# Second feed-forward layer: the remainder chunk's high and low part stacked in TensorE's rows

## The chip, the cores and the metric

The kernel runs on one core of one Trainium2 chip. The metric is the device time of one execution in microseconds (us); of the kernel before there are three timed executions, and one that the profiler recorded.

The core has five engines: TensorE (PE; its weight loads are shown as an engine of their own, PEld), VectorE (DVE), ScalarE (ACT), GpSimd (POOL) and SyncE (SP), which here issues the transfers. Engines wait for one another through semaphores.

## What is computed

The reference is one attention block and one two-layer transformer over `x` of 2 x 2048 tokens with 256 features. What matters here is the feed-forward part of each of the two layers (`HID` = 682):

```python
h = shift_token(x)
h = (h - mu) / jnp.sqrt(var + 1e-05) * lg + lb
h = h @ w1 + b1
a, g = jnp.split(h, 2, axis=-1)
h = a * jax.nn.gelu(g, approximate=False)
x = x + h @ w2 + b2
```

After the second layer the result is normalised, added to the input of this part and stored.

## The kernel before

All work is written out by hand, engine by engine; the order on each engine is the order of the code, and only semaphores tie the engines together. After the first block come, twice, an attention stage over blocks of 128 tokens and a feed-forward stage over groups of 4 x 128 = 512 tokens (8 groups per layer).

In the feed-forward stages the hidden features are cut into `FC` = 6 chunks: five of 128 columns and a sixth of `REST` = 42 (682 - 640). Below, layers are counted 0 and 1, chunks j = 0 to 5, and j = 5 is the remainder chunk. For each chunk PE forms the two halves a and g (`up`, lines 1890 to 1908), ACT takes the gelu of g (line 1296), DVE forms act_full = (a + b1) * gelu (line 2603), ACT rounds it to act_hi (line 1300), and DVE forms act_lo = act_full - act_hi (line 2608). Then PE multiplies the chunk with its rows of w2 and adds it up in the banks 4 and 5 (`down`, lines 1910 to 1923).

Every factor is kept as a high and a low part in a shorter format, and a product A x W is formed as three products: hi x hi, hi x lo, lo x hi. In `down` the act part is the stationary operand (128 tokens are its columns) and w2 the moving one (256 columns), for each of the group's four token tiles. So a chunk is 12 products; for j = 5 they use 42 of the array's rows.

PE's order in a group of index k (lines 1928 to 1944) is up(k, 0), down(k-1, 4), up(k, 1), down(k-1, 5), up(k, 2), down(k, 0), up(k, 3), then the transposes of the next group's normalised input, down(k, 1), up(k, 4), down(k, 2), up(k, 5), down(k, 3). After the last group of a layer, down(k, 4) and down(k, 5) follow. `down` waits for act_lo of its chunk; down(k, 0) waits until DVE has added the previous group's result to x (line 2586). In layer 1 DVE, ACT and POOL do the closing normalisation of the previous group as well.

act_hi and act_lo have three buffers each, chunk j uses j mod 3. The weights are loaded by SP at the start of each layer (lines 553 to 559) and split into high and low parts by DVE just ahead of the first group (w2 in lines 2562 to 2567).

In `up` the remainder chunk's columns of a and g already stand in one stationary operand of 64 + 42 = 106 columns (`REST_A` = 64).

Of the kernel before, what the change touches and what calls it, by code (L numbers as in the profile page):

```python
# [7 lines left out]
ALU = mybir.AluOpType  # L8
# [7 lines left out]
DC = D // P  # L16
# [3 lines left out]
NG = NB // GB  # L20
# [21 lines left out]
HID = 682  # L42
FC = 6
FW = 128
FULL = (FC - 1) * FW
REST = HID - FULL
REST_A = 64
# [5 lines left out]
def fw(j):  # L53
    return min(FW, HID - j * FW)


SHARE = 3 * INNER // (NG // 2)
SPLITS = 4 + NG // 2


def hs_slot(t):
# [4 lines left out]
def build(nc, x0, Wq, bq, Wk, bk, Wv, bv, Wo, bo, Wg, bg, Wc, bc, Ws, bs,  # L66
          wqkv, q_scale, k_scale, wo, ln_g, ln_b, w1, b1, w2, b2, rope_base, out):
    with ExitStack() as ctx:
# [37 lines left out]
        w2_hi = place("w2_hi", [P, FC, D], F32R)  # L106
        w2_lo = place("w2_lo", [P, FC, D], F32R)
# [33 lines left out]
        act_full = place("act_full", [P, 2, GT])  # L141
# [3 lines left out]
        act_hi = place("act_hi", [P, 3, GT], F32R)  # L145
        act_lo = place("act_lo", [P, 3, GT], F32R)
# [217 lines left out]
        raw_ffn = sem("raw_ffn")  # L364
        split_hi = sem("split_hi")
# [52 lines left out]
        act_lo_ready = sem("act_lo_ready")  # L418
# [37 lines left out]
        def _(sp):  # L456
# [87 lines left out]
            for lay in range(DEPTH):  # L544
                end_phase(sp, 3 + 2 * lay)

                sp.dma_start(ln_gb[:, 0], col(ln_g[lay])).then_inc(ffn_loaded, 16)
                sp.dma_start(ln_gb[:, 1], col(ln_b[lay])).then_inc(ffn_loaded, 16)
                for i in range(2):
                    sp.dma_start(b1_sb[0:FW, i, 0:FC - 1], b1[lay][i * HID:i * HID + (FC - 1) * FW].rearrange("(c p) -> p c", p=FW)).then_inc(ffn_loaded, 16)  # L550
                    sp.dma_start(b1_sb[0:fw(FC - 1), i, FC - 1:FC], b1[lay][i * HID + (FC - 1) * FW:(i + 1) * HID].rearrange("(c p) -> p c", c=1)).then_inc(ffn_loaded, 16)
                sp.dma_start(b2_sb[:], b2[lay].rearrange("(o n) -> o n", o=1).broadcast_to([P, D])).then_inc(ffn_loaded, 16)

                w1_in = w1[lay].rearrange("(c p) n -> p c n", p=P)
                for to, first, n in ((0, 0, FULL), (FULL, HID, FULL), (2 * FULL, HID + FULL, REST), (2 * FULL + REST_A, FULL, REST)):
                    sp.dma_start(raw[:, 0:2, to:to + n], w1_in[:, :, first:first + n]).then_inc(raw_ffn, 16)
                raw_w2 = raw[:, 2, :].rearrange("p (c n) -> p c n", n=D)
                sp.dma_start(raw_w2[0:FW, 0:FC - 1], w2[lay][0:(FC - 1) * FW, :].rearrange("(c p) n -> p c n", p=FW)).then_inc(raw_ffn, 16)
                sp.dma_start(raw_w2[0:fw(FC - 1), FC - 1], w2[lay][(FC - 1) * FW:HID, :]).then_inc(raw_ffn, 16)

                for first, last in ((0, GB), (GB, NB)):
                    with sp.Fori(first, last) as t:

                        sp.wait_ge(x_attn, 1 + lay * NB + t + 1)
                        shift_down(hs_ffn, t + t // BPB, x_sb[:, bass.ds(t, 1), P:D], 1, hs_ffn_moved)
                    if first == 0:
                        sp.wait_ge(hs_ffn_moved, 48 * (NB * lay + GB))
                        settle(sp)
                sp.wait_ge(hs_ffn_moved, 48 * NB * (lay + 1))
                settle(sp)  # L570
                sp.wait_ge(raw_ffn, 96 * (lay + 1))
                settle(sp)
                sp.wait_ge(ffn_split, 4 * (lay + 1))
                settle(sp)

                if lay + 1 < DEPTH:
                    sp.dma_start(wo_sb[:], wo[lay + 1].rearrange("(c p) n -> p c n", p=P)).then_inc(wo_loaded, 16)
                    sp.dma_start(raw[:, 0:2], wqkv[lay + 1].rearrange("(c p) n -> p c n", p=P)).then_inc(raw_attn, 16)
                    load_rope_operands(lay + 1)
                    arrive(sp)  # L580
                    with sp.Fori(0, NG) as g:
                        sp.wait_ge(x_ffn, 1 + (lay * NG + g + 1) * 2)
                        shift_down(hs_attn, g * GB + g // GPB, x_sb[:, bass.ds(g * GB, GB), P:D], GB, hs_attn_moved)
                    sp.wait_ge(hs_attn_moved, 48 * NG * (lay + 1))
                    settle(sp)
                    sp.wait_ge(raw_attn, 16 * (lay + 2))
                    settle(sp)
                    sp.wait_ge(small_loaded, 64 * (lay + 2))
                    settle(sp)
                    await_phase(sp, 4 + 2 * lay)  # L590
# [736 lines left out]
        def _(pe):  # L1327
# [288 lines left out]
            for lay in range(DEPTH):  # L1616
# [293 lines left out]
                def down(k, j):  # L1910

                    w = fw(j)
                    pe.wait_ge(act_lo_ready, FC * k + j + 1)
                    if j == 0:

                        pe.wait_ge(x_ffn, 1 + 2 * k)
                    for i in range(GB):
                        to = bank[:, 4 + i // 2, (i % 2) * D:(i % 2 + 1) * D]
                        tok = slice(i * P, (i + 1) * P)
                        pe.matmul(to, act_hi[0:w, j % 3, tok], w2_hi[0:w, j], start=(j == 0 and i % 2 == 0), stop=False, skip_group_check=True)  # L1920
                        pe.matmul(to, act_hi[0:w, j % 3, tok], w2_lo[0:w, j], start=False, stop=False, skip_group_check=True)
                        mm = pe.matmul(to, act_lo[0:w, j % 3, tok], w2_hi[0:w, j], start=False, stop=(j == FC - 1), skip_group_check=True)  # L1922
                    mm.then_inc(w2_used, 1)

                n0 = lay * (NG + 1)
# [31 lines left out]
        def _(dve):  # L1957
# [301 lines left out]
            for lay in range(DEPTH):  # L2259
# [266 lines left out]

                n0 = lay * (NG + 1)
                raw_w2 = raw[:, 2, :].rearrange("p (c n) -> p c n", n=D)
                W2_PARTS = ((slice(0, FW), slice(0, FC - 1)), (slice(0, fw(FC - 1)), slice(FC - 1, FC)))

                def first_apply():

# [16 lines left out]
                dve.wait_ge(hs_ffn_moved, 48 * (NB * lay + GB))  # L2549
                settle(dve)  # L2550
                norm_stats(n0, 0)
                dve.wait_ge(raw_ffn, 96 * (lay + 1))
                for c in range(DC):
                    dve.tensor_copy(w1_hi[:, c], raw[:, c, 0:W1C]).then_inc(split_hi, 1)
                first_apply()
# [3 lines left out]
                step(NB + 3, 1)  # L2559
                dve.wait_ge(ffn_loaded, 16 * 7 * (lay + 1))  # L2560
                norm_full(n0)
                for p, c in W2_PARTS:
                    dve.tensor_copy(w2_hi[p, c], raw_w2[p, c]).then_inc(split_hi, 1)
                dve.wait_ge(split_hi, SPLITS * lay + DC + 4)
                settle(dve)
                for p, c in W2_PARTS:
                    dve.tensor_tensor(w2_lo[p, c], raw_w2[p, c], w2_hi[p, c], ALU.subtract).then_inc(ffn_split, 1)
# [20 lines left out]
                def group(u, i, first, before):  # L2588
                    g = u * 2 + i
                    k = lay * NG + g  # L2590
                    n = n0 + g + 1
                    for j in range(FC):
                        w = fw(j)

                        if j < FC - 1:
                            dve.wait_ge(a_ps, (FC - 1) * k + j + 1)
                            a = bank[0:w, 2 + j % 2]
                        else:
                            a = bank[REST_A:REST_A + REST, j % 2]
                        dve.wait_ge(g_ready, FC * k + j + 1)  # L2600
                        if j >= 2 or not first:
                            dve.wait_ge(act_lo_ready, FC * k + j - 1)
                        dve.scalar_tensor_tensor(out=act_full[0:w, j % 2], in0=a, scalar=b1_sb[0:w, 0, j:j + 1],  # L2603
                                                 in1=gelu_sb[0:w, j % 2], op0=ALU.add, op1=ALU.mult).then_inc(act_ready, 1)
                        dve.wait_ge(act_hi_ready, FC * k + j + 1)
                        if j >= 3 or not first:
                            dve.wait_ge(w2_used, FC * k + j - 2)
                        dve.tensor_tensor(act_lo[0:w, j % 3], act_full[0:w, j % 2], act_hi[0:w, j % 3], ALU.subtract).then_inc(act_lo_ready, 1)  # L2608
                        if j == 0:
                            if first:  # L2610
                                dve.wait_ge(hs_ffn_moved, 48 * NB * (lay + 1))
                            norm_stats(n, (g + 1) % NG)
                        if j == 1:
                            if not first:
                                add_up(k - 1, g - 1)
                        if j == 2 and before:
                            last_moments(g - 1, 1 - i)
                        if j == 3:
                            norm_full(n)
                    if i == 1 and lay + 1 < DEPTH:  # L2620

                        dve.wait_ge(split_hi, SPLITS * lay + DC + 4 + u + 1)
                        dve.tensor_tensor(wqkv_lo[:, :, bass.ds(u * SHARE, SHARE)], raw[:, 0:2, bass.ds(u * SHARE, SHARE)],
                                          wqkv_hi[:, :, bass.ds(u * SHARE, SHARE)], ALU.subtract)

# [51 lines left out]
```

## Time and profile before

| | us |
|---|---|
| median of three runs | 1626.11 |
| lowest, highest | 1626.02, 1630.84 |
| profiled execution | 1626.5 |
| its span, first to last instruction | 1624.8 |
| PE busy in the span | 1522.8 |
| DVE busy | 1164.7 |
| ACT busy | 1008.3 |
| POOL busy | 703.6 |

Busy times of different engines lie beside one another and don't add up to the span. A matmul's duration in the trace includes time in which the next one is already running, so spacing, the distance between the starts of two products, tells what a product costs. The feed-forward stage of layer 0 lies from about 735 to 940 us, that of layer 1 from about 1402 to 1612 us.

### The profile page before, as it was taken

To read this page: it belongs to the slowest core of one execution; us is meant where nothing else is said; L and a number is where in the kernel's file an instruction comes from. 1 tells how busy PE (TensorE), PEld (TensorE's weight loads), DVE (VectorE), ACT (ScalarE), POOL (GpSimd) and SP (SyncE) were. 2 spreads that over 40 slices of the span, in tenths; PEclk is the share of its full clock that TensorE was granted. 3 is DMA by queue.
4 is the path that set the end of the run, shared out by engine and by line. 5 is a ranking of instruction groups with operands and counts; after the bars stand their busy time and mean duration, and the time that the engine had idled before them with its cause. 6 is when DMAs were issued, how large, how long until landed. Compare 5 with 4: busy or idle time off the path is not lost.

```text
span 1624.8 us, 34995 instructions
## 1 busy us (share of the span) xinstructions
PE 1522.8 (94%) x9948; PEld 1225.1 (75%) x9948; DVE 1164.7 (72%) x3484; ACT 1008.3 (62%) x2562; POOL 703.6 (43%) x781
## 2 busy tenths in 40 slices
PE   8999992899999999988999959999999999799996
PEld 8658781688878888867888847778788777588885
DVE  6564586688888888876656558888888888666664
ACT  4222575577777777764544537777777778345553
POOL 3013155555555555523222245555555554243442
PEclk8799996899999999999999979999999999899998
DMA  5000423100000000002000020000000000100101
GB/s 173 1 1 2 144 93 103 56 7 6 5 5 5 5 5 5 5 8 80 14 14 6 13 62 5 6 5 5 5 5 5 5 5 5 32 27 27 52 26 52
DMA packets 57498, 43.92 MB, mean 27 GB/s; under 512 B 13206, under 2 KB 55378, under 8 KB 57426
## 3 DMA queue, kind: packets, MB, share of 16 engines
q1 hardware_dynamic: 57426, 43.05, 8.7%
q8 instruction: 34, 0.56, 0.1%
q14 instruction: 38, 0.31, 0.1%
HBM read 26.24 MB, written 8.39 MB: 21 GB/s over the span
## 4 chain that ended last, share of the span: by engine, by line
PE 79%; DVE 7%; ACT 4%; issue 4%; POOL 2%; DVEq 1%; ACTq 1%; DMA 0%; POOLq 0%; PEldq 0%; SPq 0%
PE bank L1754 8%; PE bank L1840 8%; PE bank L1808 7%; PE bank L1767 7%; PE bank L1682 6%; PE bank L1683 5%; PE bank L1684 5%; PE bank L1706 4%; PE bank L1905 3%; PE bank L1906 3%; PE bank L1907 3%; PE bank L1566 2%; PE bank L1352 2%; PE bank L1920 2%; PE bank L1922 2%
## 5 line engine op out<-in xcount | busy, mean ns | idle before, releaser
L767 POOL TENSOR_TENSOR rnorm<-sumsq,neg_half 128x8 f32<-128x8 f32 x128 | 210.9, 1648 | 202.7 <-DVE sumsq L2336 202.7
L1168 ACT ACTIVATE prob<-prob,neg_max 128x256 f32<-128x256 f32 x512 | 253.4, 500 | 1.6 <-DVE neg_max L2417 1.5
L781 POOL TENSOR_TENSOR qk_cos<-qk_cos,qk_sin 128x512 f32<-128x512 f32 x128 | 163.5, 1277 | 134.4 <-DVE qk_cos L2299 133.8
L1682 PE MATMUL bank<-wqkv_hi,hT_hi 128*128 128x512 f32 x384 | 176.9, 461 | 2.9 <-DVE hT_lo L2285 1.9
L1684 PE MATMUL bank<-wqkv_hi,hT_lo 128*128 128x512 f32 x384 | 154.0, 401 | 0.0
L1683 PE MATMUL bank<-wqkv_lo,hT_hi 128*128 128x512 f32 x384 | 153.9, 401 | 0.0
L1905 PE MATMUL bank<-h_hi,w_hi 128*128 128x512 f32 (+1 forms) x352 | 143.2, 407 | 10.3 <-POOL h_lo L822 10.3
L1754 PE MATMUL bank<-kT,qT 64*128 64x256 f32 x1024 | 146.1, 404 | 2.1 <-DVE neg_max L2417 2.0
L1300 ACT ACTIVATE act_hi<-act_full 128x512 fp32r<-128x512 f32 x96 | 60.9, 634 | 140.3 <-DVE act_full L2603 140.3
L1199 ACT ACTIVATE pT<-bank 128x512 f32<-128x512 f32 x256 | 144.5, 591 | 1.9 <-PE bank L1840 1.8
L1906 PE MATMUL bank<-h_hi,w_lo 128*128 128x512 f32 (+1 forms) x352 | 140.9, 400 | 0.0
L1907 PE MATMUL bank<-h_lo,w_hi 128*128 128x512 f32 (+1 forms) x352 | 140.8, 400 | 0.0
L1840 PE MATMUL bank<-pT,v_sb 128*64 128x128 f32 x2048 | 140.2, 279 | 0.5 <-ACT pT L1199 0.5
L2608 DVE TENSOR_TENSOR act_lo<-act_full,act_hi 128x512 fp32r<-128x512 f32 x96 | 87.6, 912 | 69.2 <-ACT act_hi L1300 69.2
L2452 DVE TENSOR_SCALAR prob<-prob,pinv 128x256 f32<-128x256 f32 x320 | 115.9, 396 | 29.2 <-DVE pinv L2446 4.4
L1808 PE MATMUL bank<-ident,prob 128*128 128x128 f32 x1024 | 133.6, 273 | 2.8 <-ACT prob L1177 2.6
L1840 PEld LDWEIGHTS bank<-pT,v_sb 128*64 128x64 f32 x2048 | 109.1, 136 | 32.3 <-ACT pT L1199 21.5
L2603 DVE SCALAR_TENSOR_TENSOR act_full<-bank,b_sb,gelu_sb 128x512 f32<-128x512 f32 x96 | 71.9, 749 | 84.2 <-ACT gelu_sb L1296 60.1
L1767 PE MATMUL bank<-wo_sb,oT 128*128 128x256 f32 x512 | 123.9, 386 | 8.7 <-issue 8.7
L1808 PEld LDWEIGHTS bank<-ident,prob 128*128 128x128 f32 x1024 | 117.4, 141 | 13.3 <-DVE prob L2452 4.1
L1754 PEld LDWEIGHTS bank<-kT,qT 64*128 64x128 f32 x1024 | 88.8, 187 | 42.5 <-issue 33.1
L2314 DVE TENSOR_TENSOR qk_sin<-bank,rope 128x512 f32<-128x512 f32 x128 | 88.5, 692 | 42.3 <-ACT qk_sq L1090 40.7
(268 smaller groups left out, 3758.9 us busy)
## 6 DMA issues: line engine op xcount, KB each, us to landing
x_sb<-in_L_attn_hidden_states SPq DMA_DIRECT2D x8, 512.0 KB, 7.1
x_in<-in_L_attn_hidden_states SPq DMA_DIRECT2D x8, 512.0 KB, 5.3
x_scratch<-x_in SPq DMA_DIRECT2D x8, 512.0 KB, 3.0
f_x<-x_scratch SPq DMA_DIRECT2D x8, 512.0 KB, 4.1
out<-f_y SPq DMA_DIRECT2D x8, 512.0 KB, 3.0
raw<-in_L_ffn_w SPq DMA_DIRECT2D x6, 640.0 KB
hs_attn<-x_sb SPq DMA_DIRECT2D x16, 224.0 KB
hs_ffn<-x_sb SPq DMA_DIRECT2D x64, 56.0 KB, 2.0
```

Of the source, the lines that this page charges most:

```text
L767: pool.tensor_tensor(rnorm[:, part * HEADS:(part + 1) * HEADS], sumsq[:, which * HEADS:(which + 1) * HEADS], neg_half[:, 0:HEADS], ALU.pow ...
L1168: act.activation(prob[:, h], prob[:, h], ACT.Exp, bias=neg_max[:, h:h + 1], scale=-1.0, accum_out=psums[:, h:h + 1]).then_inc(exped, 1)
L1682: pe.matmul(bank[:, to], hT_hi[:, c], wqkv_hi[:, c, cols], start=(c == 0), stop=False)
L1683: pe.matmul(bank[:, to], hT_hi[:, c], wqkv_lo[:, c, cols], start=False, stop=False)
L1684: mm = pe.matmul(bank[:, to], hT_lo[:, c], wqkv_hi[:, c, cols], start=False, stop=(c == DC - 1))
L1754: mm = pe.matmul(bank[:, 3 + e, (j % 2) * 2 * P:(j % 2 + 1) * 2 * P], qT[rows64, j], kT[rows64, j].rearrange("p a b -> p (a b)"), start=Tr ...
L1767: mm = pe.matmul(bank[:, 5, 0:D], oT[:, c], wo_sb[:, c], start=(c == 0), stop=(c == INNER // P - 1))
L1808: tr = pe.transpose(bank[:, 6 - j % 2, ((h % 2) * 2 + c) * P:((h % 2) * 2 + c + 1) * P], prob[:, h, c], ident[:])
L1840: mm = pe.matmul(bank[e * DH:(e + 1) * DH, 7, j * P:(j + 1) * P], v_sb[:, c, h * DH:(h + 1) * DH], pT[:, j % 2, (e * 2 + c) * P:(e * 2 + c ...
L1905: pe.matmul(to, w1_hi[:, c, cols], h_hi[:, half, c], start=(c == 0), stop=False)
L1906: pe.matmul(to, w1_lo[:, c, cols], h_hi[:, half, c], start=False, stop=False)
L1907: mm = pe.matmul(to, w1_hi[:, c, cols], h_lo[:, half, c], start=False, stop=(c == DC - 1))
```

## The change

For the remainder chunk the high part of act stands in rows 0 to 41 and the low part in rows 64 to 105 of the same buffer (DVE writes it there). w2_hi gets the same 42 rows a second time in rows 64 to 105, and zeros between. One product over 106 rows then gives hi x hi + lo x hi, and a second over 42 rows gives hi x lo. So each of the four token tiles has two products instead of three. For this SP loads the 42 rows of w2 twice, and DVE zeroes rows 32 to 63, waits for that, and casts the 42 rows twice.

```diff
 # SP, at the start of a layer
-                sp.dma_start(raw_w2[0:fw(FC - 1), FC - 1], w2[lay][(FC - 1) * FW:HID, :]).then_inc(raw_ffn, 16)
+                for at in (0, REST_A):
+                    sp.dma_start(raw_w2[at:at + REST, FC - 1], w2[lay][(FC - 1) * FW:HID, :]).then_inc(raw_ffn, 16)
...
 # PE, down(k, j), for each token tile
+                        if j == FC - 1:
+                            pe.matmul(to, act_hi[0:REST_A + REST, j % 3, tok], w2_hi[0:REST_A + REST, j], start=False, stop=False, skip_group_check=True)
+                            mm = pe.matmul(to, act_hi[0:w, j % 3, tok], w2_lo[0:w, j], start=False, stop=True, skip_group_check=True)
+                            continue
                         pe.matmul(to, act_hi[0:w, j % 3, tok], w2_hi[0:w, j], start=(j == 0 and i % 2 == 0), stop=False, skip_group_check=True)
                         pe.matmul(to, act_hi[0:w, j % 3, tok], w2_lo[0:w, j], start=False, stop=False, skip_group_check=True)
-                        mm = pe.matmul(to, act_lo[0:w, j % 3, tok], w2_hi[0:w, j], start=False, stop=(j == FC - 1), skip_group_check=True)
+                        mm = pe.matmul(to, act_lo[0:w, j % 3, tok], w2_hi[0:w, j], start=False, stop=False, skip_group_check=True)
...
 # DVE, the split of the weights
-                W2_PARTS = ((slice(0, FW), slice(0, FC - 1)), (slice(0, fw(FC - 1)), slice(FC - 1, FC)))
+                W2_PARTS = ((slice(0, FW), slice(0, FC - 1)), (slice(0, REST), slice(FC - 1, FC)))
+                W2_TWICE = (slice(REST_A, REST_A + REST), slice(FC - 1, FC))
...
-                for p, c in W2_PARTS:
+                dve.tensor_scalar(w2_hi[32:REST_A, FC - 1], raw_w2[32:REST_A, 0], 0.0, None, ALU.mult).then_inc(split_hi, 1)
+                dve.wait_ge(split_hi, SPLITS * lay + DC + 3)
+                for p, c in (*W2_PARTS, W2_TWICE):
                     dve.tensor_copy(w2_hi[p, c], raw_w2[p, c]).then_inc(split_hi, 1)
...
 # DVE, act_lo
-                        dve.tensor_tensor(act_lo[0:w, j % 3], act_full[0:w, j % 2], act_hi[0:w, j % 3], ALU.subtract).then_inc(act_lo_ready, 1)
+                        lo = act_lo[0:w, j % 3] if j < FC - 1 else act_hi[REST_A:REST_A + REST, j % 3]
+                        dve.tensor_tensor(lo, act_full[0:w, j % 2], act_hi[0:w, j % 3], ALU.subtract).then_inc(act_lo_ready, 1)
```

The rest of the diff counts the semaphores on (one more transfer, two more steps of the split).

On PE, a remainder chunk of a layer's first groups, between two `up` chunks, reads before (w_hi and w_lo are w2's parts where act stands beside them, w1's where h does; the sizes are the output's):

```order
L1907 MATMUL bank<-h_lo,w_hi 128x512
L1920 MATMUL bank<-w_hi,act_hi 128x256 [waits act_lo_ready]
L1921 MATMUL bank<-w_lo,act_hi 128x256
L1922 MATMUL bank<-w_hi,act_lo 128x256
L1920 MATMUL bank<-w_hi,act_hi 128x256
```

and now:

```order
L1908 MATMUL bank<-h_lo,w_hi 128x512
L1922 MATMUL bank<-w_hi,act_hi 128x256 [waits act_lo_ready]
L1923 MATMUL bank<-w_lo,act_hi 128x256
L1922 MATMUL bank<-w_hi,act_hi 128x256
L1923 MATMUL bank<-w_lo,act_hi 128x256
```

The product with act_lo is gone from each token tile; those of line 1922 now use 106 rows, those of line 1923 use 42, one after the other, where all twelve used 42 before.

On DVE, the split of w2 ahead of a layer's first group reads before:

```order
L2525 TENSOR_SCALAR h_full<-bank,ln_gb 128x512 [waits nT_hi]
L2563 CAST w_hi<-raw 128x1280
L2563 CAST w_hi<-raw 42x256
L2567 TENSOR_TENSOR w_lo<-raw,w_hi 128x1280 [waits split_hi]
L2567 TENSOR_TENSOR w_lo<-raw,w_hi 42x256
L2603 SCALAR_TENSOR_TENSOR act_full<-bank,b_sb,gelu_sb 128x512 [waits g_ready,a_ps]
```

and now:

```order
L2530 TENSOR_SCALAR h_full<-bank,ln_gb 128x512 [waits nT_hi]
L2568 TENSOR_SCALAR w_hi<-raw 32x256
L2571 CAST w_hi<-raw 128x1280 [waits split_hi]
L2571 CAST w_hi<-raw 42x256 x2
L2575 TENSOR_TENSOR w_lo<-raw,w_hi 128x1280 [waits split_hi]
L2575 TENSOR_TENSOR w_lo<-raw,w_hi 42x256
L2611 SCALAR_TENSOR_TENSOR act_full<-bank,b_sb,gelu_sb 128x512 [waits g_ready,a_ps]
```

The zeroing, a wait for it and one cast have come in ahead of the first act_full.

## Rows read from the trace of the kernel before

**Rows 1.** the page's busy times: us, share of the span, instructions

```profile
PE 1522.8 (94%) x9948; PEld 1225.1 (75%) x9948; DVE 1164.7 (72%) x3484; ACT 1008.3 (62%) x2562; POOL 703.6 (43%) x781
```

**Rows 2.** windows: length; busy PE, PEld, DVE, ACT, POOL; clock, DMA; layer 0, the end

```profile
761.00:811.00 50.00, 50.00 (x292) 42.93 (x291) 31.04 (x57) 24.44 (x44) 14.21 (x15) 1.00 0.05 11
1610.60:1612.00 1.40, 1.38 (x7) 1.08 (x6) 0.00 (x0) 0.00 (x0) 0.00 (x0) 0.50 0.62 219
```

**Rows 3.** groups by shape, PE: busy us, mean ns, idle before

```profile
L1922 PE MATMUL bank<-w_hi,act_lo 128*128 128x256 f32 x320 | 89.9, 281 | 0.0
...
L1922 PE MATMUL bank<-w_hi,act_lo 42*128 42x256 f32 x64 | 18.0, 282 | 0.0
```

**Rows 4.** PE in order of time: start, us, engine, line, shape; a remainder chunk

```profile
791.73 0.40 PE L1906 MATMUL bank<-h_hi,w_lo 128*128 128x512 f32 x1
791.96 0.40 PE L1907 MATMUL bank<-h_lo,w_hi 128*128 128x512 f32 x1
792.29 0.39 PE L1920 MATMUL bank<-w_hi,act_hi 42*128 42x256 f32 x1
792.51 0.28 PE L1921 MATMUL bank<-w_lo,act_hi 42*128 42x256 f32 x1
...
793.69 0.28 PE L1922 MATMUL bank<-w_hi,act_lo 42*128 42x256 f32 x1
793.90 0.50 PE L1905 MATMUL bank<-h_hi,w_hi 128*128 128x512 f32 x1
794.23 0.39 PE L1906 MATMUL bank<-h_hi,w_lo 128*128 128x512 f32 x1
```

**Rows 5.** weight loads in order of time, the same chunk

```profile
791.73 0.19 PEld L1907 LDWEIGHTS bank<-h_lo,w_hi 128*128 128x128 f32 x1
792.29 0.18 PEld L1920 LDWEIGHTS bank<-w_hi,act_hi 42*128 42x128 f32 x1 [0.37 <-issue]
792.39 0.19 PEld L1921 LDWEIGHTS bank<-w_lo,act_hi 42*128 42x128 f32 x1
```

**Rows 6.** order of time, a 96-row product of the first stage

```profile
189.86 0.41 PEld L1599 LDWEIGHTS bank<-vw,pTw 96*128 96x128 f32 x2
...
190.07 0.60 PE L1599 MATMUL bank<-vw,pTw 96*128 96x256 f32 x2
```

**Rows 7.** PE in order of time: first products of remainder chunks, and the last

```profile
817.53 0.39 PE L1920 MATMUL bank<-w_hi,act_hi 42*128 42x256 f32 x1
...
918.52 0.39 PE L1920 MATMUL bank<-w_hi,act_hi 42*128 42x256 f32 x1
...
938.30 0.38 PE L1920 MATMUL bank<-w_hi,act_hi 42*128 42x256 f32 x1
...
1433.38 0.39 PE L1920 MATMUL bank<-w_hi,act_hi 42*128 42x256 f32 x1
...
1586.97 0.39 PE L1920 MATMUL bank<-w_hi,act_hi 42*128 42x256 f32 x1
...
1609.65 0.38 PE L1920 MATMUL bank<-w_hi,act_hi 42*128 42x256 f32 x1 [2.19 <-DVE act_lo L2608]
...
1611.57 0.41 PE L1922 MATMUL bank<-w_hi,act_lo 42*128 42x256 f32 x1
```

**Rows 8.** DVE in order of time: a group's first act_full, layer 1

```profile
1429.26 0.75 DVE L2603 SCALAR_TENSOR_TENSOR act_full<-bank,b_sb,gelu_sb 128x512 f32<-128x512 f32 x1 [0.60 <-PE bank L1907]
...
1583.75 0.75 DVE L2603 SCALAR_TENSOR_TENSOR act_full<-bank,b_sb,gelu_sb 128x512 f32<-128x512 f32 x1
```

**Rows 9.** groups by shape, DVE: layer 0's start, then layer 1's

```profile
L2563 DVE CAST w_hi<-raw 42x256 fp32r<-42x256 f32 x1 | 1.3, 1344 | 0.0
L2603 DVE SCALAR_TENSOR_TENSOR act_full<-bank,b_sb,gelu_sb 128x512 f32<-128x512 f32 x1 | 0.8, 752 | 1.4 <-PE bank L1907 1.4
...
L2567 DVE TENSOR_TENSOR w_lo<-raw,w_hi 42x256 fp32r<-42x256 f32 x1 | 0.4, 407 | 0.0
...
L2603 DVE SCALAR_TENSOR_TENSOR act_full<-bank,b_sb,gelu_sb 128x512 f32<-128x512 f32 x1 | 0.8, 750 | 0.8 <-PE bank L1907 0.8
```

More of the change, by code:

```diff
@@ L57 @@
 SHARE = 3 * INNER // (NG // 2)
-SPLITS = 4 + NG // 2
+SPLITS = 6 + NG // 2
 def hs_slot(t):
@@ L570, in _ @@
                 settle(sp)
-                sp.wait_ge(raw_ffn, 96 * (lay + 1))
+                sp.wait_ge(raw_ffn, 112 * (lay + 1))
                 settle(sp)
@@ L2551, in _ @@
                 norm_stats(n0, 0)
-                dve.wait_ge(raw_ffn, 96 * (lay + 1))
+                dve.wait_ge(raw_ffn, 112 * (lay + 1))
                 for c in range(DC):
@@ L2561, in _ @@
                 norm_full(n0)
-                for p, c in W2_PARTS:
+                dve.tensor_scalar(w2_hi[32:REST_A, FC - 1], raw_w2[32:REST_A, 0], 0.0, None, ALU.mult).then_inc(split_hi, 1)
+                dve.wait_ge(split_hi, SPLITS * lay + DC + 3)
+                for p, c in (*W2_PARTS, W2_TWICE):
                     dve.tensor_copy(w2_hi[p, c], raw_w2[p, c]).then_inc(split_hi, 1)
-                dve.wait_ge(split_hi, SPLITS * lay + DC + 4)
+                dve.wait_ge(split_hi, SPLITS * lay + DC + 6)
                 settle(dve)
@@ L2620, in group @@
                     if i == 1 and lay + 1 < DEPTH:
-                        dve.wait_ge(split_hi, SPLITS * lay + DC + 4 + u + 1)
+                        dve.wait_ge(split_hi, SPLITS * lay + DC + 6 + u + 1)
                         dve.tensor_tensor(wqkv_lo[:, :, bass.ds(u * SHARE, SHARE)], raw[:, 0:2, bass.ds(u * SHARE, SHARE)],
```

## The prediction

> **What bounds the kernel now.** I read the page's busy times first, then the windows of the feed-forward stages, then the order in time of TensorE (PE) and of its weight loads around one remainder chunk, and last the starts of all remainder chunks together with what VectorE (DVE) waits for. "Remainder chunk" is the chunk of 42 hidden columns (j = 5) of the second product; "group" is 512 tokens. There are 8 groups in each of 2 layers, so 16 remainder chunks.
>
> PE is busy 94% of the span [rows 1]. In the middle of layer 0's feed-forward stage it is busy for all 50 of 50 us, at a granted clock of 1.00, the 2.4 GHz level [rows 2]: there PE's own stream is the limit and every nanosecond added to it or taken from it moves the end. Two groups follow one another in 817.53 - 792.29 = 25.24 us [rows 4, 7]. In layer 1 it is not so clean. From the first remainder chunk (1433.38) to the seventh (1586.97) six periods take 153.59 us [rows 7], where six of 25.24 would be 151.44: 2.15 us more. From the seventh to the eighth (1609.65) it is 22.68 us, against 938.30 - 918.52 = 19.78 us in layer 0 [rows 7]: 2.90 us more, most of it the 2.19 us that PE waits for act_lo. So in layer 1 PE has 5.05 us of idle time, given to it by DVE and ScalarE (ACT), which also carry the closing normalisation there.
>
> **The change part by part.**
>
> *Products removed.* Each remainder chunk had 4 token tiles x 3 products and has 4 x 2 now. Inside the run of 42-row products one follows another every (793.69 - 792.51)/10 = 0.118 us [rows 4]. Four fewer: -0.47 us per chunk.
>
> *Changes of height added.* Look at both ends of the run in [rows 4, 5]. The last 128-row product before it starts at 791.96, and the first 42-row product only at 792.29: 0.33 us on, where such products of 512 columns start 0.23 us apart (791.73 to 791.96). Then 0.22 us pass to the second 42-row product instead of 0.118. The loads say why: the load for the 128-row product of 791.96 had begun 0.23 us ahead of it (791.73), but the first 42-row load begins at 792.29, together with its own product and after 0.37 us of idle on the load side, and the second runs ahead again (792.39 for 792.51). At the other end it is the same: 0.21 us from the last 42-row product (793.69) to the 128-row one (793.90) instead of 0.118, then 0.33 to the next. So a step between the two heights costs about 0.09 us in which the array runs empty, and 0.10 us of a weight load that nothing covers: 0.19 us. The height alone costs nothing: a 42-row product lasts 282 ns and a 128-row one of the same columns 281 [rows 3]. The step costs.
>
> In the old order a chunk has two steps, one in and one out. In the new order each token tile has one product over 106 rows (42 high, 22 of zero weight, 42 low) and then one over 42 rows. A 96-row load in the first stage is begun 0.21 us ahead of its product (189.86 for 190.07, [rows 6]), as 128-row loads are, so I take 106 rows to belong with 128. Then the step in falls away, and there is one between each of the 8 products and one at the way out: 8 steps instead of 2. Six more at 0.19 us are +1.14 us. With the products removed: +0.67 us per chunk. The trace has no run in which the height alternates product by product. Bounds: nothing for a step leaves -0.47; only the 0.09 us leaves +0.07; and if a product whose load was uncovered also delays the next step fully, each spacing is 0.39 - 0.07 = 0.32 us [rows 4] instead of 0.31, which gives +0.75. I take +0.67, as both halves of the price are seen together at every step in the trace.
>
> The Trainium skill's "TensorEngine Tiling (Array Packing)", section "Key Properties", says that changing the tiling mode, not just the tile, drains the TensorE. It gives no price; the trace agrees with it at both ends of the run. Its rule speaks for a drain at each of the eight steps, which no row of this case shows, and with the row's price that is the sum above.
>
> *Layer 0.* PE is the limit, so seven chunks give 7 x 0.67 = 4.7 us. The eighth, at 938.30, is waited for by the next stage; it has no step saved at its beginning, since its start hangs on act_lo, so 0.67 + 0.09 = 0.8. Layer 0: +5.5 us.
>
> *Layer 1.* Here the added time first eats the idle time. With periods of 25.24 + 0.67 = 25.91 the seventh chunk would start at 1433.38 + 155.5 = 1588.8, 1.9 us later than now. DVE's first act_full of a group waits for PE's first product of that group, 1433.38 - 1429.26 = 4.12 us ahead of the remainder chunk [rows 7, 8]; that puts the last group's at 1584.7, against 1583.75 now [rows 8]. So the last act_lo comes 0.0 (if DVE makes it up) to 1.0 us later; I take 0.8. The last chunk itself runs from 1609.65 to 1611.57 + 0.41 = 1611.98, 2.33 us, and in its second part PE has the 0.50 clock (1.2 GHz) after the idle time before it [rows 2, 7]. New: 7 x 0.31 + 0.39 = 2.56 us at full clock, 0.2 more than now; 3 x 0.31 + 4 x 0.62 + 0.7 = 4.1 us if from the fourth product on every spacing doubles with a halved clock, 1.8 more. PE idles less before it than now, so I take +0.4. Layer 1: +1.2 us, within 0.2 and 2.8.
>
> *The split of the weights.* DVE gets a zeroing of 32x256, a wait for it, and a third cast (42x256), once per layer. Nearest rows: 0.41 us for the subtraction of the same shape, 1.34 us for the cast of that shape [rows 9]. The three add 0.8 us by the first and up to 3 by the second. They lie ahead of DVE's first act_full, which waits 1.4 us in layer 0 and 0.8 in layer 1 for PE [rows 9]; that is the cover. What exceeds it goes through the normalisation of the next group to PE. I take 0.2 us for both layers together, 0 to 3 as bounds. The second copy of the 42 weight rows is one more transfer on SP's queue at the start of each layer, long before DVE reads it and before SP's next wait: nothing. act_lo of the chunk goes to other partitions at the same size: nothing.
>
> *Sum.* 5.5 + 1.2 + 0.2 = +6.9 us. The profiled execution took 1626.5 us (span 1624.8), the median of the three runs is 1626.11, 0.4 less: 1633.0 us.
>
> **The rivals.**
>
> *No price for a step between two products of one chunk* (the drain shows only towards the long products). For it: within the run no row shows any step. Against it: the 0.09 us at 793.69 follows a 42-row product of 256 columns, the kind that is in the new run. It would give 8 x -0.47 = -3.8 in layer 0; in layer 1 PE only idles longer, up to the last chunk, which loses four products at the halved clock, 2 x 0.118 us each: -0.9. With +0.2 for the split: 1621.6 us.
>
> The Trainium skill's "TensorE: Matmul & The Clock Gate", section "LDWEIGHTS (loading the stationary operand)", counts a load by its columns and not by its rows, and by that alone the change would come out at this rival's time; inside the run of 42-row products the trace agrees with it, at its two ends it does not.
>
> *Half the price*: only the emptying is paid, the load hides. +0.07 a chunk, 1.1 us over 16, and 0.2 for the split: 1627.4 us. The second load at 792.39 hides, but the first of a height nowhere does.
>
> *No slack in layer 1*: PE's delays go on to the end in full. 5.5 + 7 x 0.67 + 1.8 (the wait before the last chunk then stays, and with it the halved clock) + 0.2 = 12.2: 1638.3 us. For it: DVE waits 0.60 us for PE at the start of a group there [rows 8]. Against it: 5.05 us of idle time.
>
> **How the numbers follow.** A difference under 0.3% (4.9 us) can't be told from none here. My forecast has a chance of 0.70, no price 0.10, half the price 0.10, no slack 0.10. The forecast's own range from its bounds (5.5 to 6.1, 0.2 to 2.8, 0 to 3) is 1631.8 to 1638.0; I leave a twentieth of it below 1631.0, for terms that I have missed. That and the no-slack case give slower 0.76. Half the price lies within 0.3%, no price at its edge (-4.5 us): within 0.3% 0.19, faster 0.05. The range, 1627.0 to 1638.5, leaves out the no-price case, half of the half-price one and half of the no-slack one.
>
> **What would show it.** In the new profile a remainder chunk's eight products should start about 0.31 us apart, each load beginning with its own product; the chunk from the last 512-column product before it to the second one after it should take 2.95 us instead of 2.27. Layer 0's groups should be 25.9 us apart. PE's wait for act_lo at the end should be shorter. The prediction is wrong if the spacing stays at 0.12 us (first rival), or is near 0.21 (second), or if layer 1 grows as much as layer 0 (third).

## The result and the profile after

The changed kernel takes 1633.01 us in the median of 22 runs (1624.28 to 1638.68). Beside it the kernel before took 1627.74 us in 22 runs (1621.17 to 1634.38). The medians differ by 5.3 us. The ratio, worked out over the runs, is 1.0029 with a 95% interval of 1.0015 to 1.0042: slower by 4.7 us, within 2.4 to 6.8. The 22 executions of one kernel lie 13 to 14 us apart, more than the whole effect. The place to look is therefore the stage that the change touches, not the two spans.

The page's busy times (us, share of the span, instructions) of the changed kernel:

```profile
PE 1526.4 (94%) x9884; PEld 1218.9 (75%) x9884; DVE 1164.3 (72%) x3488; ACT 1008.6 (62%) x2562; POOL 703.2 (43%) x781
```

Against [rows 1] there are 64 products fewer (16 chunks x 4), and PE is busy 3.6 us longer: fewer instructions, more time.

PE in order of time around one remainder chunk of layer 0 (start, us, engine, line, shape), the answer to [rows 4]:

```profile
783.83 0.40 PE L1908 MATMUL bank<-h_lo,w_hi 128*128 128x512 f32 x1
784.07 0.28 PE L1922 MATMUL bank<-w_hi,act_hi 106*128 106x256 f32 x1
784.28 0.38 PE L1923 MATMUL bank<-w_lo,act_hi 42*128 42x256 f32 x1
784.59 0.38 PE L1922 MATMUL bank<-w_hi,act_hi 106*128 106x256 f32 x1
784.90 0.38 PE L1923 MATMUL bank<-w_lo,act_hi 42*128 42x256 f32 x1
...
786.15 0.38 PE L1923 MATMUL bank<-w_lo,act_hi 42*128 42x256 f32 x1
786.46 0.50 PE L1906 MATMUL bank<-h_hi,w_hi 128*128 128x512 f32 x1
786.79 0.39 PE L1907 MATMUL bank<-h_hi,w_lo 128*128 128x512 f32 x1
```

and its weight loads, the answer to [rows 5]:

```profile
783.84 0.19 PEld L1922 LDWEIGHTS bank<-w_hi,act_hi 106*128 106x128 f32 x1
784.28 0.18 PEld L1923 LDWEIGHTS bank<-w_lo,act_hi 42*128 42x128 f32 x1 [0.25 <-issue]
784.59 0.19 PEld L1922 LDWEIGHTS bank<-w_hi,act_hi 106*128 106x128 f32 x1
784.90 0.18 PEld L1923 LDWEIGHTS bank<-w_lo,act_hi 42*128 42x128 f32 x1
```

The first load over 106 rows begins 0.23 us ahead of its product (783.84 for 784.07), as the load over 128 rows in [rows 5] does: there is no step into the chunk. From then on every load begins together with its own product, and the products start 0.31 us apart. For the first pair it is 0.21, 0.09 more than 0.118: its first load was covered, so only the emptying is paid there. A load itself lasts 0.18 or 0.19 us at 42, 106 and 128 rows, here and in [rows 5]; what a change of height moves is when it begins. From the last 512-column product before the chunk (783.83) to the second one after it (786.79) it takes 2.96 us; before it was 794.23 - 791.96 = 2.27 [rows 4].

First products of further remainder chunks, in layer 0 (the third, seventh and eighth group; 784.07 above is the second's) and in layer 1 (first, seventh and eighth), and the very last product; the answer to [rows 7]:

```profile
810.00 0.28 PE L1922 MATMUL bank<-w_hi,act_hi 106*128 106x256 f32 x1
...
913.73 0.28 PE L1922 MATMUL bank<-w_hi,act_hi 106*128 106x256 f32 x1
934.30 0.38 PE L1922 MATMUL bank<-w_hi,act_hi 106*128 106x256 f32 x1
...
1430.02 0.28 PE L1922 MATMUL bank<-w_hi,act_hi 106*128 106x256 f32 x1
...
1585.60 0.28 PE L1922 MATMUL bank<-w_hi,act_hi 106*128 106x256 f32 x1
...
1607.21 0.38 PE L1922 MATMUL bank<-w_hi,act_hi 106*128 106x256 f32 x1 [1.15 <-DVE act_hi L2617]
...
1609.40 0.38 PE L1923 MATMUL bank<-w_lo,act_hi 42*128 42x256 f32 x1
```

Layer 0's groups are 25.93 us apart instead of 25.24, the last 20.57 instead of 19.78. In layer 1 the seventh chunk comes 1585.60 - 1430.02 = 155.58 us after the first (153.59 before), the eighth 21.61 us after that (22.68 before). From the first `up` product to the end of the last `down` product, layer 0's stage takes 210.57 us (205.02 before) and layer 1's 211.88 (210.09): 5.55 and 1.79 us more, 7.3 together.

What PE waited for in layer 1's stage (us in total, times, longest), before and then after, without a wait of 0.4 us for hn that both have:

```profile
PE bank L1920 <- DVE act_lo L2608: 2.2, 1, 2.2
PE bank L1920 <- DVE x_sb L2586: 1.7, 4, 0.5
```

```profile
PE bank L1922 <- DVE act_hi L2617: 1.2, 1, 1.2
```

The four waits for x_sb are gone and the last one is 1.0 us shorter. That is the idle time which a slower PE uses up.

The two profiled spans say the opposite: 1624.8 us before, 1622.5 after. The reason lies far from the change. Windows of the first 50 us (length; busy PE, PEld, DVE, ACT, POOL; granted clock, DMA) of before and of after:

```profile
0.00:50.00 50.00, 44.33 (x259) 42.23 (x259) 24.68 (x96) 21.36 (x41) 16.13 (x42) 0.80 0.44 140
```

```profile
0.00:50.00 50.00, 44.95 (x278) 40.27 (x279) 25.22 (x98) 21.65 (x42) 16.09 (x42) 0.88 0.44 140
```

The granted clock there is 0.80 and 0.88, and 0.75 in one of the runs below (e6), whose instructions up to there are the same; the first block's query projection starts at 160.79, 154.17 and 165.91 us. The 6.6 us between the first two, together with 2 us in the first attention stage, outweigh a change of 7.3 us. (Of the first 40 us of that stage the clock is at 0.50 for 10.4 before and for 7.8 after.)

### The profile page after: what moved, and what is told of

Read it like the earlier page. It is cut to its first block, busy times and chain, and to the rows that moved or that the text cites. A ratio compares the mean times of both kernels' runs of the same rounds, so it can differ in the third digit from the quotient of the medians.

```text
span 1622.5 us, 34873 instructions
## 1 busy us (share of the span) xinstructions
PE 1526.4 (94%) x9884; PEld 1218.9 (75%) x9884; DVE 1164.3 (72%) x3488; ACT 1008.6 (62%) x2562; POOL 703.2 (43%) x781
## 4 chain that ended last, share of the span: by engine, by line
PE 88%; DVE 5%; issue 2%; ACT 2%; POOL 1%; DVEq 1%; DMA 0%; ACTq 0%; POOLq 0%; PEldq 0%; SPq 0%
PE bank L1755 8%; PE bank L1841 8%; PE bank L1809 7%; PE bank L1768 7%; PE bank L1683 6%; PE bank L1684 5%; PE bank L1685 5%; PE bank L1906 5%; PE bank L1907 4%; PE bank L1908 4%; PE bank L1707 4%; PE bank L1925 2%; PE bank L1927 2%; PE bank L1926 2%; PE bank L1567 2%
## 5 line engine op out<-in xcount | busy, mean ns | idle before, releaser
L1091 ACT ACTIVATE qk_sq<-bank 128x512 f32<-128x512 f32 x128 | 76.6, 598 | 58.9 <-PE bank L1685 58.9
```

## The experiments

The theory: what counts is how many times two neighbouring products stand at different heights, 0.19 us a time; 64 rows or fewer are one height, more than 64 another. The rivals: the price belongs to the 106-row or the 42-row product itself, or to the second weight tensor or the second read of the same act rows, or half of the lost time comes from the longer split on DVE, or from layer 1's waits. The diffs, shortened, are against the changed kernel; those of e3 and e8 are against the kernel before.

**e1: the same eight products, in two runs of four.** Same work; only the order of the eight differs, so that there are two steps instead of eight.

```diff
+ for part in range(2):
+     for i in range(GB):
+         n, w2 = ((REST_A + REST, w2_hi), (w, w2_lo))[part]
+         mm = pe.matmul(to, act_hi[0:n, j % 3, tok], w2[0:n, j], start=False, stop=(part == 1), ...)
```

> The changed kernel with the eight products of a remainder chunk in another order: first the four over 106 rows, then the four over 42. Theory (each change of height costs 0.19 us, a product 0.118): 8 products, 2 changes, so groups of layer 0 follow one another in 25.24 - 0.47 = 24.77 us (25.93 in the changed kernel, 25.24 before), and layer 0's feed-forward stage is 3.8 us shorter than before. In layer 1 the period stays near 25.9, since DVE and ACT set it there (PE only idles longer); total some 4 us under before. Rival A (the 106-row product or the double buffer use itself is slow, whatever the order): period stays above 25.24. Rival B (layer 1 is set by PE as layer 0 is): layer 1's stage shrinks by as much as layer 0's, total 8 us under before.

PE in order of time at one chunk (x4 are four products in a row):

```profile
784.43 0.40 PE L1908 MATMUL bank<-h_lo,w_hi 128*128 128x512 f32 x1
784.66 0.63 PE L1923 MATMUL bank<-w_hi,act_hi 106*128 106x256 f32 x4
785.23 0.74 PE L1923 MATMUL bank<-w_lo,act_hi 42*128 42x256 f32 x4
785.90 0.50 PE L1906 MATMUL bank<-h_hi,w_hi 128*128 128x512 f32 x1
786.24 0.39 PE L1907 MATMUL bank<-h_hi,w_lo 128*128 128x512 f32 x1
```

From 784.43 to 786.24 it takes 1.81 us: 1.15 less than the changed kernel with the very same products, or 0.19 for each of six steps. The median is 1621.46 us (11 runs) beside 1628.14 for the kernel before: 0.9956, interval 0.9939 to 0.9973, so 7.2 us less, within 4.4 and 9.9. Neither a product over 106 nor one over 42 rows is dear; the alternation is. This version is faster than the kernel before, and by that ratio than the changed kernel, beside which it was not timed. Layer 0's stage is 201.83 us, 3.2 less than before (3.8 expected), layer 1's 209.80, 0.3 less. The two make 3.5 us, near the 4 expected; the timed gain is larger, which the part on the sum comes back to.

**e2: one height throughout.** The second product also runs over 106 rows, with zeros in rows 42 to 105 of w2_lo.

```diff
- mm = pe.matmul(to, act_hi[0:w, j % 3, tok], w2_lo[0:w, j], start=False, stop=True, ...)
+ mm = pe.matmul(to, act_hi[0:106, j % 3, tok], w2_lo[0:106, j], start=False, stop=True, ...)
+ # DVE, at the split: rows 32 to 63 and 64 to 105 of w2_lo set to zero
```

> The changed kernel with the second product over 106 rows too, against zeros in the low weights (DVE zeroes 32 + 42 rows more per layer). Theory: 8 products and no change of height at all, so spacing 0.118 throughout, groups of layer 0 in 25.24 - 0.47 - 2 x 0.19 = 24.39 us, layer 0's stage 6.8 us shorter than before; layer 1 held near 25.9 by DVE and ACT, so total 6 to 7 us under before, less up to 1 us for the longer split. Rival A (it is the second weight tensor or the second read of the same act rows that delays): spacing stays at 0.3 us. Rival B (layer 1 set by PE): total 13 us under before.

PE in order of time, the first, second and last product of a chunk and the one behind it, and then what PE waited for in layer 1:

```profile
789.59 0.28 PE L1922 MATMUL bank<-w_hi,act_hi 106*128 106x256 f32 x1
789.71 0.28 PE L1923 MATMUL bank<-w_lo,act_hi 106*128 106x256 f32 x1
...
790.42 0.28 PE L1923 MATMUL bank<-w_lo,act_hi 106*128 106x256 f32 x1
790.53 0.40 PE L1906 MATMUL bank<-h_hi,w_hi 128*128 128x512 f32 x1
```

```profile
PE bank L1925 <- DVE x_sb L2596: 7.4, 6, 1.3
PE bank L1922 <- DVE act_hi L2619: 2.2, 1, 2.2
```

The products are 0.12 us apart, with no step at either end: the stretch around the chunk is 1.42 us, 1.54 (8 x 0.19) less than in the changed kernel. But layer 0's stage is 202.01 us, no shorter than e1's, though each chunk is 0.39 us shorter. Six periods there are 24.36 to 25.13, not all 24.4, and PE waits for x_sb four times, 1.5 us together. In layer 1 it waits 7.4 us, and that stage stays at 209.89. Below about 24.9 us a group in layer 0, and 25.9 in layer 1, PE no longer sets the pace. PE's wait ends with DVE's x_sb, but DVE is not full: it is busy for 81.7 of the 130 us from 770 on, and there waits most for ACT (19.0 us in act_lo, 18.3 in act_full). So it is the chain between DVE and ACT that holds the groups; which link of it would have to be shortened, no run tried. My gain for layer 0, 6.8 us, was too high by what this chain takes back: the stage is 3.0 us shorter. The median is 1622.33 us (12 runs), 0.9972 of before, interval 0.9953 to 0.9992, so 4.6 us less, within 1.3 and 7.7; this and e1's interval overlap. The spacing of 0.12 us with the same two weight tensors and the same act rows read twice rules out rival A of the expectation.

**e3: the steps without the saving.** Three products again, act_lo in its own buffer, but the first product over 106 rows (rows 42 to 105 of w2_hi zero). That is 12 products and 8 steps.

```diff
- pe.matmul(to, act_hi[0:w, j % 3, tok], w2_hi[0:w, j], ...)
+ h = REST_A + REST if j == FC - 1 else w
+ pe.matmul(to, act_hi[0:h, j % 3, tok], w2_hi[0:h, j], ...)
  pe.matmul(to, act_hi[0:w, j % 3, tok], w2_lo[0:w, j], ...)
  mm = pe.matmul(to, act_lo[0:w, j % 3, tok], w2_hi[0:w, j], ...)
+ # DVE, at the split: rows 32 to 63 and 64 to 105 of w2_hi set to zero
```

> The kernel before, all twelve products kept, but the first of each token tile over 106 rows (rows 42 to 105 of the weights are zero, so the result is the same), the other two over 42. Theory: 12 products and 8 changes of height: groups of layer 0 in 25.24 + 6 x 0.19 = 26.38 us, stage of layer 0 9 us longer than before; in layer 1 PE becomes the limit at 26.38. Rival A (a change costs 0.09 only, the load hides): 25.8. Rival B (changes are free, the stacking of high and low in one operand is what cost): 25.24 or below.

PE in order of time at one chunk and behind it:

```profile
787.70 0.28 PE L1921 MATMUL bank<-w_hi,act_hi 106*128 106x256 f32 x1
787.91 0.38 PE L1922 MATMUL bank<-w_lo,act_hi 42*128 42x256 f32 x1
788.14 0.28 PE L1923 MATMUL bank<-w_hi,act_lo 42*128 42x256 f32 x1
788.34 0.39 PE L1921 MATMUL bank<-w_hi,act_hi 106*128 106x256 f32 x1
...
790.36 0.28 PE L1923 MATMUL bank<-w_hi,act_lo 42*128 42x256 f32 x1
790.57 0.80 PE L1905 MATMUL bank<-h_hi,w_hi 128*128 128x512 f32 x1
791.16 0.63 PE L1906 MATMUL bank<-h_hi,w_lo 128*128 128x512 f32 x1
...
794.07 0.40 PE L1907 MATMUL bank<-h_lo,w_hi 128*128 128x512 f32 x1
```

Some groups are 26.41 us long: 25.24 + 1.17, six steps at 0.195 each. But of the six full periods in layer 0 four are 27.9, and two of the six in layer 1. There the 512-column products behind the chunk last 0.63 us instead of 0.40 until about 794. The windows show why: the granted clock is at its higher level during the chunk, at 0.50 (1.2 GHz) behind it, and back afterwards:

```profile
787.70:790.50 2.80, 2.80 (x13) 1.74 (x11) 1.84 (x7) 0.63 (x1) 1.53 (x3) 1.00 0.00 0
790.60:793.60 3.00, 3.00 (x8) 2.44 (x8) 1.29 (x2) 2.35 (x7) 0.23 (x1) 0.50 0.00 0
794.30:797.30 3.00, 3.00 (x20) 2.74 (x19) 0.89 (x2) 1.35 (x3) 0.00 (x0) 1.00 0.24 58
```

PE is shown busy in the whole of all three. The stages take 221.84 and 220.27 us, 16.8 and 10.2 more than before. In layer 0 the steps themselves are 9.4 of it (8 x 1.17); the other 7.4 are five falls of the clock (in four full periods and the last one) at 1.5 us each. One execution took 1648.1 us. So the price of a step is confirmed, and the fall of the clock came unexpected; what in the chunk brings it about, no run separates.

**e4: the split alone.** DVE's longer split and the second transfer, with PE's twelve products and act_lo as before.

```diff
- lo = act_lo[0:w, j % 3] if j < FC - 1 else act_hi[REST_A:REST_A + REST, j % 3]
+ lo = act_lo[0:w, j % 3]
+ # PE: the three products of before
```

> The changed kernel's loads and split of the weights (second copy of 42 rows, zeroing, wait, third cast), but the products and act_lo as before. Theory: the split's 0.8 us of DVE are mostly covered: groups of layer 0 in 25.24 us, the stage of each layer 0 to 0.5 us longer than before, all of it ahead of the first group's transposes. Rival (the zeroing or the casts collide with GpSimd): up to 3 us longer per layer.

The stages are 204.90 and 210.12 us (205.02 and 210.09 before); one execution took 1625.58. The split costs nothing that can be seen in either total. Two things differ in layer 1, and they cancel. The last chunk's first product waits as long as before, yet its twelve products take 1.67 us instead of 2.33. PE in order of time there, and the window:

```profile
1609.40 0.38 PE L1921 MATMUL bank<-w_hi,act_hi 42*128 42x256 f32 x1 [2.18 <-DVE act_lo L2613]
...
1610.80 0.27 PE L1923 MATMUL bank<-w_hi,act_lo 42*128 42x256 f32 x1
```

```profile
1609.40:1611.10 1.70, 1.67 (x12) 1.47 (x12) 0.00 (x0) 0.00 (x0) 0.00 (x0) 1.00 0.84 298
```

The clock stays full after the same wait. So the 0.50 of [rows 2] belonged to that execution and does not follow from the wait. What e4 saves there (0.66 us) it has lost at the stage's start, where the first chunk comes 32.25 us after the first `up` product (31.49 before). That could be the split's doing; the windows of the first 6 us behind that product, of before, of the changed kernel and of e4, speak for the clock:

```profile
1401.89:1407.89 6.00, 6.00 (x19) 4.81 (x20) 4.62 (x4) 1.13 (x2) 2.33 (x1) 0.69 0.07 18
```

```profile
1397.90:1403.90 6.00, 6.00 (x16) 4.71 (x17) 5.63 (x6) 0.69 (x1) 2.87 (x1) 0.56 0.00 0
```

```profile
1400.95:1406.95 6.00, 6.00 (x15) 4.79 (x16) 5.60 (x6) 0.69 (x1) 2.86 (x1) 0.55 0.00 0
```

PE is busy in all 6 us of each, but at 0.50 for about 3.7 us of them before and for 5.3 and 5.4 in the other two: 1.6 us more at half the speed are 0.8 us. In layer 0, where the first chunk comes 32.08 us behind that product before and 31.99 in e4, the split adds nothing.

**e5: the changed kernel once more**, timed anew beside the kernel before.

> The changed kernel once more, timed in five rounds and traced, since single executions of either kernel spread by more than 10 us. Theory (the change adds 7.3 us, all of it in the two feed-forward stages, as the first trace has it): stages of 210.5 and 211.9 us again, groups of layer 0 in 25.93 us, and the median 5 to 8 us over before. Rival (something outside the feed-forward stages takes part of it back): stages as said, but the time under 4 us over before, and the stretch between the two feed-forward stages shorter than before's 461.9 us in this trace too.

1629.42 us (12 runs) beside 1628.33 (17 runs): ratio 1.0011, interval 0.9995 to 1.0026. The stages are 210.84 and 211.94 us, as in the first trace within 0.3. So the stages repeat, and the timed difference is smaller: 1.8 us by the ratio, within -0.8 and 4.2, so by this timing alone there may be none. The two intervals share 1.0015 to 1.0026. The stretch between the two stages is 461.4 us, under the 461.9 of before. So the expected 5 to 8 us were missed, and both signs of the rival came true: something outside the two stages takes part of the cost back.

**e6 and e7: where the border between the heights lies.** The second product over 64 rows, and over 72 (zeros in w2_lo from row 42 on).

```diff
- mm = pe.matmul(to, act_hi[0:w, j % 3, tok], w2_lo[0:w, j], start=False, stop=True, ...)
+ mm = pe.matmul(to, act_hi[0:64, j % 3, tok], w2_lo[0:64, j], start=False, stop=True, ...)   # e6; 72 in e7
```

> The changed kernel with the second product over 64 rows instead of 42 (the low weights' rows 42 to 63 are zero). If 42 and 64 rows are one height for the array: spacing 0.30 us and groups of layer 0 in 25.93 us as in the changed kernel. If only the number of rows differing matters, the same; if 64 belongs with 106, spacing 0.118 and groups of about 24.8 us, as with both products over 106 rows.

> The changed kernel with the second product over 72 rows (rows 42 to 71 of the low weights zero); the first stays at 106. If the array knows a few heights and 72 and 106 are one of them: spacing 0.118, no load beginning with its own product, groups of layer 0 as with both over 106 (about 24.8 us). If any difference in the number of rows costs: spacing 0.30 us and 25.93 us as in the changed kernel.

PE's products of line 1923 in e6 and in e7 (duration in ns, lowest, median and highest; first and last start):

```profile
L1923 PE MATMUL bank<-w_lo,act_hi x64: 379/380/380, 771.9 to 1623.7; 64*128 64x256 f32 x64
```

```profile
L1923 PE MATMUL bank<-w_lo,act_hi x64: 279/280/289, 765.1 to 1606.7; 72*128 72x256 f32 x64
```

All 64 products pay the step at 64 rows, none at 72. The stretch around the chunk is 2.96 us in e6, as in the changed kernel, and 1.43 in e7, as in e2. So 64 rows, like 42, stand at another height than 106; 72 rows stand with 106, and 106 with 128. Between 64 and 72 the border was not narrowed, and no run puts a product over 64 rows beside one over 42. Single executions took 1638.54 and 1621.63 us.

**e8: twelve products, no step.** The kernel before with all three products over 106 rows (zeros in the rows of w2 that aren't used).

```diff
- # the three products over w rows
+ h = REST_A + REST if j == FC - 1 else w
+ pe.matmul(to, act_hi[0:h, j % 3, tok], w2_hi[0:h, j], ...)
+ pe.matmul(to, act_hi[0:h, j % 3, tok], w2_lo[0:h, j], ...)
+ mm = pe.matmul(to, act_lo[0:h, j % 3, tok], w2_hi[0:h, j], ...)
```

> The kernel before with all twelve products of a remainder chunk over 106 rows (rows 42 to 105 of both weight parts zero): nothing removed, but no change of height is left. Theory: the step in and the step out go, 2 x 0.19 = 0.38 us a chunk: from the last 512-column product before the chunk to the second after it 2.27 - 0.38 = 1.89 us; groups of layer 0 in 25.24 - 0.38 = 24.86 us, or near 24.9 where DVE and ACT hold them. Rival (the gaps at the ends come from the turn between the two kinds of products, not from the height): 2.27 and 25.24 us stay.

The stretch around the chunk is 1.90 us, 0.37 less than before, for two steps; layer 0's groups are 24.81 to 24.92 us apart, its stage 202.48 (205.02), layer 1's 210.28. One execution took 1615.99 us. Filling up to 106 rows alone gives almost what e1 and e2 give in layer 0.

The stretch around a chunk puts all of it into one table; p is a product (0.118 us), s a step:

| | products, steps | measured us | against before | 4p = 0.47, s = 0.19 |
|---|---|---|---|---|
| before | 12, 2 | 2.27 | | |
| after, e5, e6 | 8, 8 | 2.96 | +0.69 | +0.67 |
| e1 | 8, 2 | 1.81 | -0.46 | -0.47 |
| e2, e7 | 8, 0 | 1.42, 1.43 | -0.85, -0.84 | -0.85 |
| e3 | 12, 8 | 3.44 | +1.17 | +1.14 |
| e8 | 12, 0 | 1.90 | -0.37 | -0.38 |

## Why the prediction was right, and where it was not exact

*The price of a step* (0.09 us of an empty array and 0.10 of an uncovered load) was right: the five rows of the table other than before agree within 0.03 us a chunk, and the load rows show both halves. The rivals "no price" and "half the price" fall: the spacing is 0.31, not 0.12 or 0.21.

The Trainium skill's "TensorEngine Tiling (Array Packing)", section "Key Properties", has the rule that a change of tiling mode drains the TensorE. e1 agrees with it: the same eight products lose 1.15 us a chunk when only the changes between them are removed. That the border lies between 64 and 72 rows (e6, e7) fits the row tilings of 64 and of 128 rows that the same page lists under "Available Configurations".

*106 rows belong with 128*: right, with no step into the chunk.

*Layer 0, +5.5 us*: 5.55 in the first trace, 5.82 in e5. Chunk to chunk it is 155.60 - 151.48 = 4.12 for six periods and 0.79 for the last, and the last chunk itself 0.88 longer, 5.8 in all; the way from the first `up` product to the first chunk (32.08 us before, 31.84 and 32.11 after) varies with the clock at the stage's start.

*Layer 1, +1.2 us*: the trace has 1.79, and 1.85 in e5. The idle time took up the delays as argued: six periods that are 0.69 us longer each put the seventh chunk 2.0 us later (1.9 expected) and the eighth 0.9 later (0.8 expected), not 4.1 and 4.9. The rival "no slack in layer 1" falls with that. The last chunk takes 1609.78 - 1607.21 = 2.57 us, as expected at full clock (2.56). The step that was mis-sized is the one after that, "+0.4 taken": I set 2.57 against the 2.33 us of [rows 7], and took the halved clock there for a result of the wait before it. e4, e1 and e2 wait 2.2 us there too and keep the full clock, and e4's twelve products take 1.67 us. Like for like the last chunk costs 0.9 us more and layer 1 therefore 0.9 + 0.9 = 1.8 us. That the trace's 1.79 is the same number is chance: it is 0.9 for the chunks, 0.24 for the last one against the halved clock, and 0.63 before the first chunk, where e4 has 0.76 and the clock accounts for it.

*The split, 0.2 us*: nothing by e4, though the split did grow, from 6.7 to 7.3 us in layer 0. The rows from which I priced it were not those of an undisturbed DVE. In order of time, DVE's subtraction before, and then the two casts of 42x256 and the same subtraction in the changed kernel:

```profile
735.58 3.07 DVE L2567 TENSOR_TENSOR w_lo<-raw,w_hi 128x1280 fp32r<-128x1280 f32 x1 [0.53 <-DVE w_hi L2563]
```

```profile
726.84 2.46 DVE L2571 CAST w_hi<-raw 42x256 fp32r<-42x256 f32 x1
729.33 0.29 DVE L2571 CAST w_hi<-raw 42x256 fp32r<-42x256 f32 x1
729.77 1.49 DVE L2575 TENSOR_TENSOR w_lo<-raw,w_hi 128x1280 fp32r<-128x1280 f32 x1
```

GpSimd's addition to x_sb runs from 734.87 to 737.29 before and from 726.19 to 729.15 after. What DVE does beside it is long: the subtraction before (3.07 us, 1.49 in the other nine traces) and the first cast after (2.46 us against 0.29 for the second). The 1.34 us of the prediction's cast [rows 9] was taken beside GpSimd too (h_lo, 731.84 to 734.90); where nothing of GpSimd's runs beside it (e2, e7, e8), a cast of that shape takes 0.28. So the collision with GpSimd, a rival in e4's expectation, was there before and after and only moved to another instruction.

*The sum.* +6.9 us was predicted; the two stages grew by 7.3 in the first trace and 7.7 in e5, and by the terms like for like it is 5.8 + 1.8 = 7.6. The timed difference is smaller, 4.7 and 1.8 us by the two ratios (5.3 and 1.1 between the medians). That the predicted time is the measured median is therefore partly luck: the kernel before is at 1627.74 in 22 runs, not at 1626.11 as in the first three, which makes up for a change that came out 1.6 us smaller.

What lies between the traces and the timed difference is the granted clock. For each of these executions its mean over the whole span is on record (for the kernel before, in the 39 timed beside e1, e2 and e5). Within a kernel 0.001 more of it goes with 1.3 to 1.5 us less. At the same clock, 0.963, seven executions of the changed kernel (five of the 22, two of e5) take 1635.7 us in the mean and nine of the kernel before 1627.8: 7.9 us, close to the 7.3 and 7.7 of the stages. But the mean clock is 0.963 for the kernel before, 0.966 for the changed kernel's 22 executions and 0.967 for e5, and that hides part of the cost. e1 has 0.966 as well, so its timed gain is larger than its stages give: at 0.965 its three executions lie 2.8 us under six of the kernel before, where the stages give 3.5.

Whether the change itself brings the higher clock is open. The second attention stage, which the change does not touch, takes 449.9 to 450.6 us in the traces of after, e5 and e6, and 450.8 to 452.4 in the other seven. Of its first 30 us the clock is at 0.50 for 5.2 to 8.1 us in those three and for 7.4 to 10.6 in the seven. The shorter stage gives back about 1 us. But e3 has the same steps and 452.4, so the steps alone are not the reason, and no run was made for it.

## What to carry to other kernels

Count the places where neighbouring products have a different height class (here 42 and 64 rows against 72, 106 and 128), not the products: here such a place cost 0.19 us, as much as 1.6 products of 256 columns. Group the products of one height, or fill up with zero rows to the other; a taller product cost nothing more. And judge a change of a few us by the stage that it touches in the traces, or by executions of equal granted clock, as executions of one kernel here lie up to 14 us apart, and the traces differ by up to 13 us before the changed stage is reached.

## What the runs showed of the hardware

- Beside products over 106 rows, a product over 64 rows paid the step in all 64 cases, one over 72 in none (380 against 280 ns). Rows of zeros count: e2, e7 and e8 only add such rows.
- In e3, behind 2.9 us of a stepping chunk, the granted clock fell to 0.50 for some 3 us in half of the full periods, at 1.5 us each, though PE is shown busy throughout. Behind the changed kernel's 2.4 us of steps it never did (25.91 to 25.94 us in all periods but the last).
- After the same wait of 2.2 us for the last chunk the clock was 0.50 in the second part of the chunk in one execution [rows 2] and 1.00 in e4.
- The early clock moves this kernel's time more than the change does: the first block's query projection began between 154.2 and 165.9 us in ten traces, the earliest with 0.88 as the granted clock of the first 50 us, the latest with 0.75.
- DVE instructions beside GpSimd's addition of 128x1024 took longer: 2.46 against 0.29 us for a cast of 42x256, 3.07 against 1.49 us for a subtraction of 128x1280.
- Once PE is relieved, the next limit is close: the chain between DVE and ACT holds layer 0's groups at about 24.9 us and layer 1's at 25.9, so that e1 with 0.39 us more a chunk is no slower than e2.
